# Attention by pairs of key blocks, straight-line programs, head loads on ScalarE's queue, and a new order of the output rows

### Which function is being tuned?

```python
x = x + attn_a(layernorm(x))          # the change acts here
x = x + ffn(layernorm(x))             # experts, top 2 of 8
x = x + attn_b(layernorm(x))
x = x + ffn(layernorm(x))

def attn_a(x):                        # H = 16 heads, dk = 16
    q, k, v = (x @ Wq.T), (x @ Wk.T), (x @ Wv.T)      # split in heads
    scores = where(causal, einsum('bthd,bshd->bhts', q, k) / sqrt(dk), -inf)
    out = einsum('bhts,bshd->bthd', softmax(scores), v).reshape(B, T, D)
    return out @ Wo.T
```

### Which lines change?

The projection and the attention are written out without hardware loops. In the projection the transposes of the next chunk move between the two halves of the values, and ScalarE's queue, from the fourth chunk on, issues the loads of the heads for the first two units; SyncE did so behind the sixth chunk and at the end. The constants are no longer a stage of their own: GpSimd makes the first ones at the start of the projection, the others during the attention. The wait for the stored parts moves from the end of the projection into the attention.

In the attention the weights of a unit have room for three key blocks in place of two, and the products with the values are done for two key blocks at a time: four groups per unit. Before, they were done for one key block at a time, and between the two halves of a block other scores could come. In `out_rows` the waits for the constants move to their first use, and the turning, the logits and the scaling come one tile later, in another order on ScalarE and VectorE. Every stage is closed without the drain of GpSimd.

```diff
-def rotating(eng, body):
-    for u in range(2):
-        body(u, u % 3)
-    with eng.Fori(0, (U - 4) // 3, 1) as i:
-        for s in range(3):
-            body(3 * i + (2 + s), (2 + s) % 3)
-    for u in range(U - 2, U):
+def rotating(body):
+    for u in range(U):
         body(u, u % 3)
...
-    with nc.Block() as block:
+    with nc.Block(no_gpsimd_drain=True) as block:
...
# project_qkv, SyncE
-                if last and s == 0:
-                    for m in range(4):
-                        sp.wait_ge(part_out[m], 32 * 2)
-                    load_heads(sp, g, qk_dram, 0, 0)
                 store(c, s)
...
-            paired(sp, CH, step)
-            sp.wait_ge(g["kq_in"], LOADS)
-            load_heads(sp, g, qk_dram, 1, 1)
-            for m in range(4):
-                sp.wait_ge(part_out[m], 32 * CH)
+            paired(sp, CH, step, CH // 2 - 1)
...
# project_qkv, ScalarE
+            def heads_of(c):
+                u, r = divmod(c - 3, len(Q_RUNS))
+                if u == 0 and r == 0:
+                    for m in range(4):
+                        act.wait_ge(part_out[m], 32 * 2)
+                if u == 1 and r == 0:
+                    act.wait_ge(g["kq_in"], LOADS)
+                load_heads(act, g, qk_dram, u, u, Q_RUNS[r:r + 1])
...
+                if not (last and s == 1):
+                    turned(c + 1, 1 - s)
+                if 3 <= c:
+                    heads_of(c)
                 act.wait_ge(v0_done, c + 1)
...
# project_qkv, TensorE
+                    if half == 1 and not (last and s == 1):
+                        turn(c + 1, 1 - s)
                     if not (first and s == 0):
                         pe.wait_ge(copied, c)
...
# attend_a
-    Pt = mem.sb("Pt", [P, 2, HG, S])
+    Pt = mem.sb("Pt", [P, HG, sum(S - P * kb for kb in range(3))])
...
+            load_heads(sp, g, qk_dram, 1, 1, Q_RUNS[2:])
+            for m in range(4):
+                sp.wait_ge(g["part_out"][m], 32 * (T // 512))
             max_rows(0, 0)
...
-                    if not (first and kb < 2):
-                        used = kb - 1 if kb < 6 else kb - 3
-                        act.wait_ge(pv_done, QB * u + used)
+                    if not (first and kb < 3):
+                        act.wait_ge(pv_done, QB * u + freed_by(kb))
...
-            after = {ends[kb + 1] - 1: kb for kb in range(4)}
-            after.update({ends[0] - 1: 7, ends[5]: 4, ends[6]: 5, NS - 1: 6})
+            after = {ends[0] - 1: 6, ends[2] - 1: 0, ends[4] - 1: 2, NS - 1: 4}
...
+            def values_of_pair(u, s, kb):
+                for k in (kb, kb + 1):
+                    for c in range(kb // 4, 2):
+                        values(u, s, k, c)
...
# out_rows, TensorE
-            pe.wait_ge(w_in, 16)
-            pe.wait_ge(c_in, 48)
...
-                if 0 <= j - 7 < NT:
-                    turn(j - 7)
-                if 0 <= j - 8 < NT:
-                    logits(j - 8)
+                if 0 <= j - 8 < NT:
+                    turn(j - 8)
+                if 0 <= j - 9 < NT:
+                    logits(j - 9)
```

More of the change, by code:

```diff
@@ L140, in project_qkv @@
     pad_done = mem.sem("pad_d")
-    part_out = [mem.sem(f"part_out{m}") for m in range(4)]
+    part_out = g["part_out"]
     def value_rows(c, s, half):
@@ L204, in root, with turned, step @@
                 act.activation(std[:, s, :], mv[:, s, :, 1], ACT.Sqrt, bias=g["eps"][:, :]).then_inc(std_done, 1)
-            root(0, 0)
-            def step(c, s, first, last):
+            def heads_of(c):
[6 more added lines that the diff above has]
+                load_heads(act, g, qk_dram, u, u, Q_RUNS[r:r + 1])
+            def turned(c, s):
                 act.wait_ge(t_done, c + 1)
                 act.copy(nT[:, s, 1, :], p_t[:, 1, :]).then_inc(nT1_done, 1)
+            act.wait_ge(g["eps_done"], 1)
+            root(0, 0)
+            turned(0, 0)
+            def step(c, s, first, last):
                 for m in range(4):
@@ L279, in step @@
                             normalise(c + 1, 1 - s)
+                if more:
+                    turned(c + 1, 1 - s)
                 dve.wait_ge(v1_done, c + 1)
@@ L287, in _, with turn @@
             pe.wait_ge(w_in, 48)
-            def step(c, s, first, last):
+            pe.wait_ge(g["ident_done"], 1)
+            def turn(c, s):
                 pe.wait_ge(n_done, c + 1)
-                if not (first and s == 0):
-                    pe.wait_ge(nT0_done, c)
-                    pe.wait_ge(nT1_done, c)
                 for k in range(KD):
@@ L297, in step @@
                 mm.then_inc(t_done, 1)
+            turn(0, 0)
+            def step(c, s, first, last):
                 pe.wait_ge(nT0_done, c + 1)
@@ L399, in weights, with freed_by @@
     def weights(kb, h, q0, q1):
-        shift = 512 if kb >= 6 else 0
-        return Pt[:, kb % 2, h, q0 - shift:q1 - shift]
-    with nc.Block() as block:
+        first = [S * (kb % 3) - P * sum(range(kb % 3)) for kb in range(4)] + [S, S + 4 * P, 2 * S - P, 2 * S + P]
+        at = first[kb] - P * kb
+        return Pt[:, h, at + q0:at + q1]
+    def freed_by(kb):
+        return (-4, -2, 0, 1, 2, 2, 3, 3)[kb]
+    with nc.Block(no_gpsimd_drain=True) as block:
         @block.sync
@@ L487, in step @@
                                    ACT.Exp, scale=DK ** -0.5).then_inc(exp_done, 1)
-                    if i == ends[0] + 2 and not first:
+                    if i == ends[1] - 2 and not first:
                         copy_out(u - 1, 1)
-                    if i == ends[0] + 3 and not first:
+                    if i == ends[1] - 1 and not first:
                         store(u - 1, 1)
-                    if i == ends[4]:
+                    if i == ends[5] - 1:
                         copy_out(u, 0)
-                    if i == ends[4] + 1:
+                    if i == ends[5]:
                         store(u, 0)
-            rotating(act, step)
+            rotating(step)
             copy_out(U - 1, 1)
@@ L584, in values @@
                     mm.then_inc(pv_done, 1)
+            def values_of_pair(u, s, kb):
+                for k in (kb, kb + 1):
+                    for c in range(kb // 4, 2):
+                        values(u, s, k, c)
             SHARE = 4
-            after = {ends[kb + 1] - 1: kb for kb in range(4)}
-            after.update({ends[0] - 1: 7, ends[5]: 4, ends[6]: 5, NS - 1: 6})
+            after = {ends[0] - 1: 6, ends[2] - 1: 0, ends[4] - 1: 2, NS - 1: 4}
             work = []
             for i, (kb, h, n, a, b) in enumerate(steps):
-                work.append(("scores", i, None, SHARE * n * (b - a) // P))
+                work.append(("scores", i, SHARE * n * (b - a) // P))
                 if i in after:
                     kb = after[i]
-                    work += [("values", kb, c, HG * (4 - max(kb - 4 * c, 0))) for c in range(kb // 4, 2)]
+                    cost = sum(HG * (4 - max(k - 4 * c, 0)) for k in (kb, kb + 1) for c in range(kb // 4, 2))
+                    work.append(("values", kb, cost))
             total = sum(w[-1] for w in work)
@@ L628, in step @@
                         left = 0
-            rotating(pe, step)
-            values(U - 1, (U - 1) % 3, QB - 1, 1)
+            rotating(step)
+            values_of_pair(U - 1, (U - 1) % 3, QB - 2)
 def tile_of(t, j):
@@ L717, in _ @@
                     load_w2(j // 2)
-                if j >= 12 and j % 4 == 0 and (j - 12) // 4 < NT // GROUP:
-                    store((j - 12) // 4)
+                if j >= 14 and j % 4 == 2 and (j - 14) // 4 < NT // GROUP:
+                    store((j - 14) // 4)
             sp.dma_start(acc[T:T + P, :], g["X"][:, 0, :]).then_inc(x_out, 16)
@@ L884, in _ @@
                     statistics(j - 2)
+                if j % GROUP == 2 and 0 <= (j - 6) // GROUP < NT // GROUP:
+                    coefficients((j - 6) // GROUP)
                 if j % GROUP == 1 and 0 <= (j - 5) // GROUP < NT // GROUP:
@@ L1930, in _, with constants @@
             logits(NT - 2)
-def constants(nc, mem, g):
+def constants(mem, g):
     g["ident"] = mem.sb("ident", [P, P])
@@ L1947, in constants @@
     g["spare"] = mem.sb("spare", [P, MT])
[L1948 to L1966, removed]
@@ new lines, in later_constants @@
+def later_constants(pool, g):
+    for name, value in (("beforem", -1.0), ("onesb", 1.0),
+                        ("ones", 1.0), ("eps2", EPS * EPS)):
+        pool.memset(g[name][:, :], value).then_inc(g["set_done"], 1)
+    pool.wait_ge(g["set_done"], 3 + 4)
+    pool.affine_select(out=g["beforem"][:, :], in_=g["beforem"][:, :], compare_op=ALU.is_ge, fill=0.0, base=0,
+                       pattern=[[-1, P]], channel_multiplier=1)
+    for name, base, by_row, step, count in (("rev", E, 0, -1, E), ("ramp", 0, 0, 1, P), ("spare", T, 1, 0, MT)):
+        pool.iota(g[name][:, :], pattern=[[step, count]], base=base, channel_multiplier=by_row,
+                  allow_small_or_imprecise_dtypes=True)
```

(5 more changed lines are left out.)

83 lines of the change are left out of this document (57 added, 26 removed).

### What did one profiled run look like?

How to read it: one execution, slowest core, us unless ns; L and a number is a source line. 1 busy time by engine, 2 the same in 40 slices (tenths; PEclk the granted TensorE clock), 3 DMA queues, 4 the chain that set the end, 5 groups by cost and what they waited for, 6 DMA issues and landing times. The chain is left out here.

```text
span 1917.3 us, 32412 instructions
## 1 busy us (share of the span) xinstructions
PE 1725.4 (90%) x8300; PEld 957.7 (50%) x8301; DVE 1314.6 (69%) x2668; ACT 842.5 (44%) x1706; POOL 789.2 (41%) x771
## 2 busy tenths in 40 slices
PE   6969999999999686799999999599974999999997
PEld 3533343434343275466666666344543566666664
DVE  4638887878787077676777777258876677777774
ACT  3423666756566453333333333347763333333332
POOL 4330111111111122366666665315442566666663
PEclk9977999999999897799999999799975999999998
DMA  4662544424251256222322223400114322222222
GB/s 132 161 143 69 123 102 104 114 85 116 83 123 57 69 178 230 70 44 44 47 47 44 44 45 43 108 1 23 52 58 144 59 46 44 44 47 46 44 44 30
DMA packets 104673, 148.96 MB, mean 78 GB/s; under 512 B 18128, under 2 KB 86736, under 8 KB 101520
## 3 DMA queue, kind: packets, MB, share of 16 engines
q1 hardware_dynamic: 68176, 102.35, 19.5%
q0 software_dynamic: 31808, 37.32, 12.4%
q10 hardware_dynamic: 4608, 8.39, 1.2%
HBM read 82.54 MB, written 56.69 MB: 73 GB/s over the span
## 5 line engine op out<-in xcount | busy, mean ns | idle before, releaser
L512 DVE TENSOR_REDUCE a_mx<-a_p_sn 128x1 f32<-128x512 f32 (+3 forms) x640 | 371.8, 632 | 92.4 <-PE a_p_sn L551 62.5
L485 ACT ACTIVATE a_Pt<-a_p_st 128x512 f32<-128x512 f32 (+2 forms) x624 | 307.1, 577 | 195.2 <-PE a_p_st L565 179.3
L1270 ACT ACTIVATE e_y<-e_yb,wt 128x256 f32<-128x256 f32 x142 | 72.2, 508 | 510.2 <-DVE e_yb L1297 510.2
L1230 PE MATMUL e_p_y<-w,e_hT 128*128 x1136 | 271.0, 382 | 2.0 <-ACT e_hT L1264 2.0
L1209 PE MATMUL e_p_g<-values_then_w,e_tT 128*128 x568 | 270.7, 600 | 0.0
L1209 PE MATMUL e_p_l<-values_then_w,e_tT 128*128 x568 | 268.3, 595 | 0.0
L1230 PEld LDWEIGHTS e_p_y<-w,e_hT 128*128 128x128 f32 x1136 | 216.9, 191 | 92.0 <-issue 65.1
L548 PE MATMUL a_p_sn<-Kst,Qst 96*128 96x512 bf16 (+3 forms) x768 | 249.2, 345 | 8.1 <-DMA Qst<-qk_parts 5.5
L461 POOL TENSOR_SCALAR_AFFINE_SELECT a_Pt<-a_Pt 128x512 f32<-128x512 f32 x128 | 81.5, 637 | 423.5 <-ACT a_Pt L485 423.5
L565 PE MATMUL a_p_st<-Qst,Kst 99*128 99x512 bf16 (+3 forms) x768 | 216.0, 334 | 16.8 <-ACT a_Pt L485 14.1
L1118 POOL DMA_INDIRECT xs<-t_rows,token x142 | 141.2, 994 | 100.1 <-DVE token L1056 48.2
(11 more groups left out here) (206 smaller groups left out, 2492.0 us busy)
## 6 DMA issues: line engine op xcount, KB each, us to landing
qk_parts<-a_part SPq DMA_DIRECT2D x64, 192.0 KB, 2.8
a_Vst<-values_then_w SPq DMA_DIRECT2D x16, 512.0 KB, 16.8
o_rows<-a_OT ACTq DMA_DIRECT2D x32, 256.0 KB, 2.1
values_then_w<-in_mlp SPq DMA_DIRECT2D x16, 512.0 KB, 3.5
t_rows<-R SPq DMA_DIRECT2D x16, 512.0 KB, 3.0
R<-in_mlp_b SPq DMA_DIRECT2D x16, 512.0 KB, 7.1
Kst<-qk_parts SPq DMA_DIRECT2D x16, 384.0 KB
Qst<-qk_parts SPq DMA_DIRECT2D x16, 384.0 KB
```

What stands on the lines that cost most here:

```text
L485: act.activation(weights(kb, slice(h, h + n), a, b), p_st[:, i % RING, 0:n * (b - a)].rearrange("p (n w) -> p n w", n=n), ACT.Exp, scale=D ...
L512: dve.tensor_reduce(mx[:, hs[0]:hs[-1] + 1, place], p_sn[:, (s + k) % RING, 0:w * len(hs)].rearrange("p (h w) -> p h w", w=w), AX.X, ALU.m ...
L1230: mm = pe.matmul(p_y[:, s, 0:D], hT[:, s, k * P:(k + 1) * P], g["w2"][:, bass.ds(e, 1), k, :].rearrange("p a n -> p (a n)"), start=(k == 0 ...
```

### How fast was the old version?

| what | us |
|---|---|
| time, median of 3 runs (1917.91 to 1919.66) | 1918.77 |
| the profiled execution, its own time | 1919.07 |
| the profiled execution, its span | 1917.3 |
| TensorE busy (90% of the span) | 1725.4 |
| VectorE busy (69%) | 1314.6 |
| ScalarE busy (44%) | 842.5 |
| GpSimd busy (41%) | 789.2 |
| first instruction of `project_qkv` / of `attend_a` / of `out_rows` (start) | 4.08 / 134.38 / 653.40 |

### What was predicted before the run?

The prediction took TensorE to set the attention's pace, about 30 us a unit. It summed 20 us for the projection, 9 for output stage and drains, and 28 for the attention to 57 us, so 1862 us, range 1838 to 1889.

### What happened to the run time?

| what | before | after |
|---|---|---|
| median of 4 runs, us (lowest to highest) | 1918.34 (1916.56 to 1919.66) | 1862.14 (1861.46 to 1862.89) |
| span of the profiled execution, us | 1917.3 | 1860.2 |
| the profiled execution, its own time, us | 1919.07 | 1861.96 |
| instructions | 32412 | 29866 |

A forecast was written before the change was run, and what follows sets the result against it.

The forecast's parts named there:

- four turns: Attention: windows in which the hardware loop turns lose 3 us; writing it without loops gives 8 us.
- The pairs: Attention: half as many groups of value products save at least 15 us of weight-load waits, part lost again; 20 us net.
- TensorE's pace: Attention: TensorE, busy 49.32 of 50 us against VectorE's 40.59, sets the pace at about 30 us a unit.
- The output rows: Output stage: constants awaited at first use and the changed order of work together save 7 us.
- The waits for constants at their first use: Start of the output stage: TensorE idles 12.55 us, released by the last constants; 4 us of it come back.
- The new order: Output stage: the changed order of work was expected to save as much as the 4 us from the constants.
- The drains: Ends of stages: closing them without a drain saves 2 us.
- The projection: Projection: earlier load of X, stall for stores, idle before the attention and moved transposes together give 20 us.
- The earlier load of X: Start of the projection: X is asked for only at 4.08 us, behind the constants; about 3.5 us of that goes.
- The stall of 10.23 us: Projection: ScalarE's wait for a part's store behind head loads ends once these are spread over five chunks; some 9 us go.
- strongest way to a slower kernel: Long groups add 3 us to each of 16 units, head loads merely move the projection's stall; it ends at 1927 us.
- The 4 us for SyncE's loads before the attention: Before the attention's first matmul TensorE stands 5.51 us while SyncE issues loads and waits for stores; 4 us go.

### Why was the prediction right?

The predicted time was 1862 us, the measured one 1862.14, and the sum of 57 us is the measured sum. But its terms were wrong in both directions, and that their errors cancel is luck: projection 20 predicted, 13.1 measured; attention 28 and 17.5; output rows 7 and 14.9; stages closed without a drain 2 and 11.4.

**The main cause: the attention without its hardware loop, about 18 of 57 us.** With the straight attention alone put into the old kernel, the kernel took 1898.6 us against 1919.6, and the stage 500.6 us against 519.0. With the loop alone put back into the new one, the stage took 519.7 us against 501.5. The prediction counted 8 us for four turns, from two windows of 50 us of which one held a turn; a loop of four passes turns back three times, and at its own 3 us a turn that is 9. It saw the lost 3 us of TensorE's busy time, but not that a busy TensorE was also slower there: at that turn it stands 2.7 us, then runs at a granted clock of 0.50 for about 7 us. At another the clock stayed at 1.00, and at the third it was lower for about half as long. The units with a turn are 1.8, 5.4 and 3.9 us longer than the others, 11.1 us together. It missed as well the 0.4 us that each unit of the loop loses away from the turns (29.79 us a unit in the loop, 29.36 without). ScalarE stands at every turn, 2.6 to 3.6 us in the old kernel and 4.3 to 5.4 us with the new bodies in a loop, and a packet of an instruction queue falls into every one of these stands. That the stand is a wait for instructions is read from the times, not shown by a name in the trace. GpSimd's masks keep a loop over pairs of units in both kernels; the description of the change leaves that out, and only the other engines' programs of the attention are straight.

**The pairs: 20 us predicted, 0.7 us measured, which is within the noise.** This is the step that failed most. It said that weight loads stand 29.9 us at the start of the values' groups, and that half as many groups would save at least half of that. With the products block by block again and all else new, the attention took 502.2 us against 501.5, and the very waits were 30.8 us there and 58.6 us with pairs. These waits stand inside the groups, beside products that run without a break, so TensorE does not stand for them and their length was no measure of what could be saved. The loss that the prediction named did come: a pair keeps TensorE for 3.4 us and VectorE stands 2.7 us behind it. In the steady units the pairs still win 4.4 us; at the end of the stage, where no scores are left to fill in, pairs of up to 5.1 us at a granted clock near 0.6 make ScalarE wait, and 3.7 us go again. That loss is not steady: with the same attention, in the run that put the old output order back, the end took 38.9 us in place of 41.9.

**TensorE's pace.** The prediction took 49.32 busy us of 50 to mean that TensorE sets the pace at 30 us a unit. The units became 29.1 us long with the same work, and TensorE was then busy 48.9 and 48.6 of 50. A busy share of 98% did not mean that a unit could not get shorter. The Trainium skill, "Perfetto Trace Analysis", section "Identifying the Most-Contended Engine", says that the busy share of matmuls is not a good measure of how close TensorE is to its roof. This trace agrees, with the numbers just given.

**The output rows: 7 us predicted, 14.9 measured.** The waits for constants at their first use were expected to give 4 us and gave 5.3 (first copy of a tile 11.63 us after the stage's start before, 6.30 after). The new order was taken to be worth about as much, without a row of this stage behind it; it gave 11.3 us. The row that would have shown it stood in the old trace: between 690 and 740 us TensorE stands 4.9 us before its logits for ScalarE's copies, and their weight loads 11.7 us beside it, with TensorE busy 8.6 of 10 us. The new order has the copies made first in ScalarE's step, before the normalising; four tiles go from 10.25 to 8.05 us, and with the old order put back alone they took 10.25 again and the kernel 1878.4 us. One step more at the end of the stage takes 1.7 us back.

**The drains: 2 us predicted, 11.4 measured.** The prediction took 2 us for all the stages. Two stages end with a scatter by GpSimd, and from that scatter to the next stage passed 9.92 us with the drain and 4.25 without, the same at the end of the program. With only the drains put back the kernel took 1875.8 us and both closes were 9.9 us again. That is a length that could have been read from the old trace; at the ends of the other stages a small number was right: where the rank of the experts ends, 3 us of drain are hidden behind a later wait.

**The projection: 20 us predicted, 13.1 measured.** The earlier load of X gave the 3.3 us that were expected of 3.5, but the load of ScalarE's tables, which used to be hidden in that idle time, now stands behind VectorE's first results, 1.28 us at 6.79, so not all of it reaches the end. The stall of 10.23 us was to vanish for a gain of 9. This step failed: the stores still wait, and the stall split into four of 10.4 us together, as the prediction itself had feared in its strongest way to a slower kernel. Spread, the stalls cost some 3 us less; with the loads back at their old place one stall of 10.5 us returned, and the attention began 4 to 6.6 us later. The 4 us for SyncE's loads before the attention did come: from the last store's issue to the attention it was 4.3 us and is 0.7. But they do not show as less idle time of TensorE, which stands 7.28 us there, not 5.51, because one of the four stalls, 4.47 us, now lies in the last part, behind TensorE's last product. The chunks in between became 0.54 us shorter each (12.75 to 12.21), which fits the estimate of 0.5 us for the transposes; no run separated it from the loop that left the projection at the same time.

**The strongest way to a slower kernel** was, besides the stall that merely moves, that pairs starve VectorE and ScalarE by 3 us a unit. VectorE does wait up to 2.7 us at a time, but no unit grew: they take 29.1 us, and 29.4 without pairs.

What stays open: what takes 0.4 us in each unit of the loop away from its turns (ScalarE's stands that nothing releases have the same sum there, 5.7 us in 21 places, and are gone in the straight kernels), and why the stands at the turns are longer with the new bodies than with the old ones. It wasn't tried to place the loop so that its body is shorter.

### What carries over to other kernels?

A hardware loop around a large body is not free even when its turn is rare: look at ScalarE's and VectorE's idle time that nothing releases, at the fetches of instructions and at the granted clock behind them, and compare the period of units with and without a turn before a loop is kept. A loop on an engine off the path may stay: GpSimd's did, with units of an even 29.1 us. A wait of the weight loads is worth something only where TensorE stands as well; read both rows side by side before counting it as a gain. A stall for a transfer that is spread out is not a stall that is gone: sum up the waits for it over the whole stage. And price every term by the period of its own stage: the two terms that were put in without such a row, the order of the output rows and the drains, were wrong by a factor of three and of six.

### What did the runs show of the hardware that was not expected?

- At each backward turn of the attention's loop ScalarE stood 2.58 to 5.40 us, with one packet of an instruction queue inside each of the six stands (three in each of two kernels). TensorE stood 1.68 to 3.76 us; after five of these stands its granted clock was 0.50, after the shortest it stayed at 1.00.
- Closing a stage with a drain of GpSimd takes 5.7 us more behind an indirect scatter, twice in this program; at the end of the projection it took nothing that could be seen (0.65 us with it, 0.73 without).
- Grouping the products of the values doubled the waits of their weight loads (30.8 us in 128 places, 58.6 in 200) while the units became 0.3 us shorter: the loads wait beside a run of 32 products that takes 3.43 us without a break.
- In the output rows three of the six runs (the loop back, the old order back, the head loads back on SyncE) show in the middle of the row of tiles a stretch with a granted clock of 0.50, in which tiles take 3.4 to 5.4 us in place of 2.0 (new order) or 2.4 to 3.0 (old); the kernel after shows none there (1.00 from 639 to 692 us). About when each begins TensorE stood 1.2 to 2.2 us for rows that VectorE scales. Other stands of 1.2 us in the same runs brought no lower clock, so what decides it is not known.
